# A Mamba stage: the product with C moved from VectorE to TensorE transposes and ScalarE's scaled copies

## The diff under test

The products with C leave VectorE. After a unit's scan TensorE transposes its states in four quarters (each of two blocks of 128 tokens, both channel tiles) into two PSUM banks (`stage`). There time lies on the partitions, so a C value is a per-partition scalar, and ScalarE copies the blocks back to SBUF with C as the scale (`weigh`). TensorE transposes them once more, with accumulation in `yps` (`back`). C comes in a transposed form (`ct`) by small matmuls. The product with D becomes matmuls with a diagonal matrix (`skip`), and the gate becomes one VectorE product. In ScalarE's order the decays of unit u+1 stand ahead of the copies of unit u-1, and the projections come after both. Projections now pass through the two `stage` banks in pieces of 512, and `plan` puts them in other units, often several in one. ScalarE's table that holds both the exponential and the logarithm is loaded by hand after each group of Silu.

The diff, cut to its core:

```diff
-            if prev:
-                at[2].append(("out", 2))
-                at[5].append(("fuse",))
-            for u, use in zip((1, 3, 4, 6, 7), prep(1)):
-                at[u].append(use)
-            for u, use in zip((8, 9, 11, 12), prep(2)):
-                at[u].append(use)
+            if prev:
+                at[1] += items("out", 2)
+                at[4] += items("fuse")
+            at[2] += items("xi", 1) + items("xi", 2) + items("z", 1) + items("z", 2)
+            at[6] += items("xp", 1)
+            at[8] += items("ct", 1) + items("dt", 1)
+            at[10] += items("xp", 2)
+            at[11] += items("ct", 2) + items("dt", 2)
+            at[12] += items("z")
             if nxt:
-                for u, use in zip((13, 14, 15, 16, 17, 18, 19, 21, 22, 24), FIRST):
-                    at[u].append(use)
-            at[18].append(("out", 0))
-            at[26].append(("out", 1))
+                at[13] += items("turn")
+                at[14] += items("xi")
+                at[15] += items("xp")
+                at[16] += items("ct")
+                at[17] += items("dt", 0, (0, 1))
+                at[21] += items("dt", 0, (2, 3))
+            at[18] += items("out")
+            at[26] += items("out", 1)
...
         @block.scalar
+            def weigh(n, bank, u, i):
+
+                s, v = scale_of(u)
+                act.wait_ge(s_ready, n + 1)
+                for h, at, q, t in blocks(s, v, i):
+                    cut = slice(h * DI, (h + 1) * DI)
+                    ins = nc.scalar.activation(weighed[:, i, cut], stage[bank][:, cut], ACT.Copy,
+                                               scale=ct[s][:, t // P, q:q + 1])
+                ins.then_inc(s_taken, 1)
...
-                    for use in at.get(u, []):
...
-                        consume(n, use, row, parity_of(use, k), fresh)
...
                     if u + 1 < NU:
                         decays(b, u + 1, not prev and u == 0)
                     elif nxt:
                         decays(b + 1, 0, False)
+                    for i in range(QUART if full else 0):
+                        weigh(n, bank, pu, i)
+                        n, bank = n + 1, 1 - bank
+                    for x, use in enumerate(at[u]):
...
+                        consume(n, bank, use, row_of(use, b), (1 - k) if later else k, fresh)
+                        if silu_ends(at[u], x):
+                            nc.scalar.preload_act_table_set("natural_log_exp_and_others")
...
         @block.vector
-                    dve.wait_ge(s_c, i + 1)
-                    dve.wait_ge(s_scan, i + 1)
-                    nc.vector.tensor_tensor(hb[:, r], hb[:, r], cps[:].unsqueeze(1).to_broadcast([P, DT2, UW]),
-                                            ALU.mult).then_inc(s_g, 1)
...
         @block.tensor
+            def turn(n, bank, u, i):
+
+                s, v = scale_of(u)
+                pe.wait_ge(s_taken, n - 1)
+                for h, at, q, t in blocks(s, v, i):
+                    for d in range(DT2):
+                        to = h * DI + d * P
+                        ins = nc.tensor.transpose(stage[bank][:, to:to + P], hb[:, u % 2, d, at:at + P], g.ident[:])
+                ins.then_inc(s_ready, 1)
+
+            def back(n, b, u, i, k, reused):
...
+                pe.wait_ge(s_taken, n + 1)
+                for h, at, q, t in blocks(s, v, i):
+                    for d in range(DT2):
+                        ins = nc.tensor.matmul(yps[:, d, t:t + P], weighed[:, i, h * DI + d * P:h * DI + (d + 1) * P],
+                                               g.ident[:], start=False,
+                                               stop=(q == ST - 1 and (t + P) % min(HALF, LEN[s]) == 0),
+                                               is_transpose=True)
...
+                    if full:
+                        pe.wait_ge(s_scan, b * NU + u)
+                        turn(n, bank, pu, 0)
+                        turn(n + 1, 1 - bank, pu, 1)
+                    if u + 1 < NU:
+                        pe.wait_ge(s_u, b * NU + (u + 1))
+                        spread(b, u + 1)
...
+                    if full:
+                        turn(n + 2, bank, pu, 2)
+                        back(n, pb, pu, 0, pk, reused)
+                        turn(n + 3, 1 - bank, pu, 3)
+                        back(n + 1, pb, pu, 1, pk, reused)
+                        lag = [(n + 2, pb, pu, 2, pk, reused), (n + 3, pb, pu, 3, pk, reused)]
+                        n = n + QUART
+                    for x, use in enumerate(at[u]):
+                        produce(n, bank, use, row_of(use, b), (1 - k) if use[:2] in NEXT_ROW or use[:2] in PREV_ROW else k,
+                                False)
+                        n, bank = n + 1, 1 - bank
+                        if lag:
+                            back(*lag.pop(0))
+                    for one in lag:
+                        back(*one)
```

More of the change, by code:

```diff
@@ L1420, in mamba_phase @@
         NU = sum(UNITS)
+        PIECES = [DT2 * t // HALF for t in LEN]
         conv_w = sb("conv_w", [P, SCALES, TAPS, DI])
@@ L1440, in mamba_phase @@
               for s in range(SCALES)]
[L1441 to L1442 removed]
+        sz = [sb(f"sz{s}", [P, DT2, LEN[s]]) for s in range(SCALES)]
         dt_ = [sb(f"dt{s}", [P, DT2, LEN[s]]) for s in range(SCALES)]
         dtx = [sb(f"dtx{s}", [P, DT2, LEN[s]]) for s in range(SCALES)]
+        yg = sb("yg", [P, DT2 * SEQ])
         bc_f = sb("bc_f", [P, SEQ])
         bc = [sb(f"bc{s}", [P, LEN[s]], BF16) for s in range(SCALES)]
+        ct = [sb(f"ct{s}", [P, LEN[s] // P, ST]) for s in range(SCALES)]
         t_exp = sb("t_exp", [P, UW])
@@ L1461, in mamba_phase @@
         work = ps("work", [P, UW])
-        cps = ps("c", [P, UW])
+        stage = [ps(f"stage{k}", [P, HALF]) for k in range(2)]
         yps = ps("y", [P, DT2, UW])
@@ L1501, in mamba_phase, with items @@
         block = ctx.enter_context(nc.Block())
[L1503 to L1507, removed]
+        FOLDS = SCALES + SCALES * DT2 + 2
+        def items(kind, s=0, js=None):
+            if js is None:
+                js = range({"turn": 2, "fuse": 2, "ct": 1, "xp": -(-LEN[s] // HALF),
+                            "out": -(-LEN[s] // HALF)}.get(kind, PIECES[s]))
+            return [(kind, s, j) for j in js]
+        START = (items("turn") + items("xi") + items("xp") + items("ct") + items("dt"))
         def plan(prev, nxt):
@@ L1538, in batches, with blocks, unit_before @@
         def batches(main, eng):
-            main(0, 0, len(FIRST), plan(False, True), False, True)
+            odd = len(START) + N_FIRST
+            main(0, 0, len(START), len(START) % 2, FIRST, False, True)
             with eng.Fori(0, (BATCH - 2) // 2) as i:
[L1542 to L1552, removed]
+                main(i * 2 + 1, 1, use_base(i * 2 + 1), odd % 2, FULL, True, True)
+                main(i * 2 + 2, 0, use_base(i * 2 + 2), (odd + N_FULL) % 2, FULL, True, True)
+            main(LAST, LAST % 2, use_base(LAST), (odd + N_FULL * (LAST - 1)) % 2, FINAL, True, False)
         def piece(s, j):
             at = j * HALF
[L1557 to L1563, removed]
+            wd = min(HALF, LEN[s])
+            return [(c, (at + c) // LEN[s], (at + c) % LEN[s], wd) for c in range(0, HALF, wd)]
+        def blocks(s, v, i):
+            out = []
+            for h in range(2):
+                at = (2 * i + h) * P
+                out.append((h, at, v * NS[s] + at // LEN[s], at % LEN[s]))
+            return out
+        def unit_before(b, u):
+            return (b, u - 1) if u else (b - 1, NU - 1)
         split_no = lambda b, s: b * 3 + (s + 1)
@@ L1709, in finish, with main @@
                 nc.gpsimd.tensor_tensor(hl[:, k], hl[:, k], hh[:], ALU.add).then_inc(s_h3, 1)
-            def main(b, k, base, at, prev, nxt):
+            def main(b, k, base, odd, at, prev, nxt):
                 for u in range(NU):
-                    for use in at.get(u, []):
-                        if use == ("out", 2):
-                            interpolate(b - 1, 2, False if prev else True)
-                        elif use == ("out", 1):
+                    for use in at[u]:
+                        kind, s, j = use
+                        row = row_of(use, b)
+                        if use == ("out", 2, 0):
+                            interpolate(b - 1, 2, not prev)
+                        elif use == ("out", 1, 0):
                             interpolate(b, 1, not prev)
-                        elif use[0] == "fuse":
+                        elif use == ("fuse", 0, 1):
                             rstd(b - 1)
[L1720 to L1724, removed]
+                        elif kind == "xp" and j == -(-LEN[s] // HALF) - 1:
+                            split(row, s, s > 0 and not prev)
+                        elif kind == "dt" and (j % 2 or s == 2):
+                            softplus(row, s, j // 2 if s == 0 else 0, 1 - k if s == 0 else k, s > 0 and not prev)
```

(190 more changed lines are left out.)

311 lines of the change are left out of this document (128 added, 183 removed).

## The computation

```python
xi, z = jnp.split(x @ in_w.T, 2, axis=-1)
xc = silu(conv_b + sum(xpad[:, k:k + T, :] * conv_w[:, k] for k in range(D_CONV)))
dt, Bm, Cm = jnp.split(xc @ xp_w.T, [dtr, dtr + D_STATE], axis=-1)
dt = softplus(dt @ dt_w.T + dt_b)
A = -jnp.exp(A_log)
def step(h, inp):
    dt_t, B_t, C_t, x_t = inp
    h = h * exp(dt_t[:, :, None] * A) + (dt_t * x_t)[:, :, None] * B_t[:, None, :]
    return h, einsum('bds,bs->bd', h, C_t)
y = ys + xc * D_skip
return y * silu(z) @ out_w.T
```

## Where the time went without the edit

| | |
|---|---|
| time, median of 3 runs | 11603.24 us (11601.45 to 11609.74) |
| profiled execution, its own time | 11604.7 us |
| its span in the profile | 11602.9 us |
| TensorE busy, whole span | 8842.1 us (76%) |
| VectorE busy | 7011.9 us (60%) |
| ScalarE busy | 4374.9 us (38%) |
| GpSimd busy | 4613.6 us (40%) |
| from 6000 to 7000 us, within the Mamba stage: TensorE, VectorE, ScalarE, GpSimd busy | 697.6, 930.9, 457.7, 693.0 us |

### One profiled run, no edit

One profiled execution on the slowest core, in us unless ns is written; L12 is line 12 of the kernel. 1 busy time (PEld: TensorE's weight loads), 2 busy tenths in 40 slices (PEclk: granted clock), 3 DMA queues, 4 the chain that ended last, 5 costly groups with the idle time before them and its releaser, 6 DMA issues. The chain is left out here.

```text
span 11602.9 us, 109722 instructions
## 1 busy us (share of the span) xinstructions
PE 8842.1 (76%) x35105; PEld 4559.2 (39%) x35105; DVE 7011.9 (60%) x8170; ACT 4374.9 (38%) x5655; POOL 4613.6 (40%) x2514
## 2 busy tenths in 40 slices
PE   5578888888999931766676766666766759999999
PEld 4422222222376620333333333333333326666666
DVE  2266666666322122999999999999999972222222
ACT  1124444444411201444444444444444423333333
POOL 7601100111143045577676777777777730000000
PEclk6579999999866965888888888888888879999999
DMA  2221122222000221000000000000000000000000
GB/s 87 59 34 31 24 34 31 34 34 34 10 18 15 68 70 57 0 4 4 4 4 4 4 4 4 4 4 4 4 1 4 4 21 8 9 7 9 7 9 8
DMA packets 211102, 225.40 MB, mean 19 GB/s; under 512 B 29193, under 2 KB 163505, under 8 KB 210248
## 3 DMA queue, kind: packets, MB, share of 16 engines
q1 hardware_dynamic: 182008, 169.50, 6.9%
q0 software_dynamic: 28672, 50.72, 1.5%
HBM read 139.32 MB, written 88.87 MB: 20 GB/s over the span
## 5 line engine op out<-in xcount | busy, mean ns | idle before, releaser
L1914 DVE TENSOR_TENSOR_SCAN m_hb<-m_da,m_hb 128x2048 f32<-128x2048 f32 x448 | 2137.8, 4772 | 52.2 <-DVE m_hb L1906 3.4
L2021 PE MATMUL m_y<-m_hb,g_ident 128*128 128x512 f32 (+1 forms) x4096 | 2020.2, 634 | 37.4 <-DVE m_dtx L1857 33.3
L656 DVE TENSOR_REDUCE a_tops<-a_work 128x1 f32<-128x512 f32 x2048 | 1279.6, 684 | 435.5 <-PE a_work L743 420.4
L593 ACT ACTIVATE a_pt<-a_score 128x1024 f32<-128x1024 f32 x1024 | 1036.6, 1023 | 1330.7 <-PE a_score L770 1327.8
L1810 ACT ACTIVATE m_da<-m_dt,m_decay 128x1023 f32<-128x1023 f32 (+2 forms) x1536 | 1096.3, 781 | 910.3 <-DVE m_hb L1914 574.6
L2021 PEld LDWEIGHTS m_y<-m_hb,g_ident 128*128 128x128 f32 x4096 | 912.7, 227 | 834.4 <-issue 682.2
L2248 DVE SCALAR_TENSOR_TENSOR t_h<-t_down,t_comb,t_h 128x128 f32<-128x128 f32 x1024 | 288.4, 345 | 1573.1 <-PE t_down L2304 1573.1
L1906 DVE TENSOR_TENSOR m_hb<-m_work,m_dtx 128x2048 f32<-128x2048 f32 x448 | 1023.3, 2284 | 307.6 <-PE m_work L2009 168.2
L1919 DVE TENSOR_TENSOR m_hb<-m_hb,m_c 128x2048 f32<-128x2048 f32 x448 | 1025.1, 2288 | 46.7
L2009 PE MATMUL m_c<-m_bc,m_pick 128*128 128x512 bf16 (+1 forms) x1024 | 328.7, 422 | 936.3 <-DVE m_hb L1919 936.2
L2294 PE MATMUL t_up<-t_xt,t_up_w 128*128 128x512 f32 x2048 | 971.8, 619 | 69.4 <-ACT t_hid L2179 69.4
(11 more groups left out here) (283 smaller groups left out, 12461.9 us busy)
## 6 DMA issues: line engine op xcount, KB each, us to landing
part_rows<-a_parts SPq DMA_DIRECT2D x32, 768.0 KB, 3.7
a_qs<-part_rows SPq DMA_DIRECT2D x96, 256.0 KB, 8.8
a_ks<-part_rows SPq DMA_DIRECT2D x96, 256.0 KB, 8.9
slots_x<-e_zeros SPq DMA_DIRECT2D x20, 512.0 KB, 4.8
x_rows<-slots_x SPq DMA_DIRECT2D x16, 640.0 KB
slots_y<-x_outs SPq DMA_DIRECT2D x16, 640.0 KB, 4.5
first_layer_out<-g_h SPq DMA_DIRECT2D x16, 512.0 KB, 3.3
m_hl<-first_layer_out SPq DMA_DIRECT2D x16, 512.0 KB, 4.0
```

The costliest lines, as they stand in the source:

```text
L593: nc.scalar.activation(pt[:, s % RING, :], score[s % 2][:], ACT.Exp, scale=HD ** -0.5).then_inc(s_exp, 1)
L656: ins = nc.vector.tensor_reduce(tops[:, c, col:col + 1], work[:, cols], AX_X, ALU.max)
L1914: nc.vector.tensor_tensor_scan(every, da[:, r].rearrange("p d c -> p (d c)"), every, 0.0, ALU.mult, ALU.add).then_inc(s_scan, 1)
L2021: ins = nc.tensor.matmul(yps[:, d, c:c + wd], g.ident[:], hb[:, u % 2, d, at:at + wd], start=(v == 0 and m == 0), stop=(v == UNITS[s] - 1 ...
```

## Forecast, written ahead of the run

VectorE was taken to set the Mamba stage's pace, 9.3 us for each of 448 units; 1,025 us saved less 500 for GpSimd less 240 for stalls gave a gain of about 285 us: 11,320 us, range 10,850 to 11,720.

## On the chip

Slower: a run takes 1.9% more time than it did.

The kernel became slower: 11831.34 us (11824.11 to 11834.53) against 11605.4 us (11601.45 to 11609.74), a ratio of 1.0194 with a 95% interval from 1.0176 to 1.0211.

What follows compares the result with a forecast made beforehand.

Steps and rivals of the forecast that it cites:

- C's product off VectorE: Mamba stage: removing C's product, 2.29 us in each of 448 units, from VectorE saves at most 1,025 us.
- TensorE and ScalarE have the throughput: Per Mamba unit: TensorE's transposes about 4.9 us, ScalarE at most 6.6 us, both below the 7.1 us VectorE keeps.
- GpSimd takes back 500 us by holding the scan: Mamba units beside softplus, estimated as half: a second GpSimd step holds each scan about 2.2 us, giving back 500 us.
- Stalls of 15 us a row: Mamba stage: softplus blocks waiting for one another and bursts of convolution products cost 15 us a row, 240 us.
- The strongest way to the other side: ScalarE, held by unfinished softplus, delays copies; transposes stop, VectorE stalls 40 us a row more: about 11,960 us; slower had 0.24.

## Review

### Why the prediction was wrong

The prediction was 11,320 us, a gain of 285 us: 1,025 us for C's product, less 500 us that GpSimd would take back by holding the scan, less 240 us of new stalls. Measured was 11,831 us, a loss of 226 us. The step that failed is the term for stalls: VectorE's waits for the new path rose by 1,423 us where the sum had 240. The 500 us for GpSimd were wrong as well, the other way.

**The main cause.** VectorE now waits for ScalarE's queue. A unit's states can be overwritten only when the last transposes have read them. These need a free PSUM bank, and the banks come free by ScalarE's copies. In ScalarE's order the copies stand behind the next unit's exponentials, and behind any projection or softplus piece of the unit before; with two buffers of states VectorE can run ahead by one unit. (A third buffer was not tried.) Its idle time before the product with B rose from 307.6 to 1,576.9 us, 1,269 us more, which is more than the 1,025 us that C's product had cost. Shown by experiment: with nothing changed but ScalarE's order, the copies put ahead of the exponentials, the kernel took 11537.29 us, 294 us less, and was 0.6% faster than the kernel before (ratio 0.9936, 0.9919 to 0.9952). So the order alone is more than the whole loss, and the rest of the change is by itself a small gain. It is not all of the idle time: 1,214.9 us of it before the product with B are left with the copies first.

**What else the stalls hold.** The other large part comes through the same queue, from softplus. Its blocks share one set of scratch buffers, so ScalarE, which reads a block's input into them, must wait until GpSimd is done with the block before. ScalarE's groups of these reads, before and after:

```profile
L1775 ACT ACTIVATE m_t_exp<-m_work,m_cols 128x1024 f32<-128x1024 f32 (+2 forms) x96 | 72.8, 758 | 398.7 <-PE m_work L1988 246.9 <-POOL m_dtx L1655 151.8
```

```profile
L1787 ACT ACTIVATE m_t_exp<-m_stage,m_cols 128x512 f32<-128x512 f32 (+1 forms) x128 | 81.1, 634 | 601.7 <-POOL m_dtx L1673 556.9 <-PE m_stage L2020 44.7
```

The wait for GpSimd (m_dtx) went from 151.8 to 556.9 us, in two waits a row, and while ScalarE stands in it no copies are made. It is 563.5 us with the copies first, and 5.1 us with nine of softplus's eleven GpSimd steps left out. That edit gave 683 us in the changed kernel against 373 us in the kernel before, so 310 us of it came with the change (by single runs): by itself, too, more than the loss. The blocks' places moved as well. Before they stood at least five units apart, about 46 us at 9.3 us a unit; now two of them follow the block before after three and four units, some 20 and 27 us at 6.6 us a unit, and a long block keeps GpSimd about 44 us (from 7080.72 to 7124.41 us in the trace after). No run put the blocks further apart again, so what their places alone cost is not shown.

The convolution is the third part: leaving out three of its four taps gave 291 us. It was not taken out of the kernel before, so how much of that came with the change is not known. Neither softplus nor the convolution is new work. My reading is that before, VectorE had C's product to do while they ran, and that now they stand ahead of transposes or copies in the order of TensorE or ScalarE; no run tests that by itself. Spreading the projections over seven units in place of three gave nothing (11893.48 us, 62 us more). That run also had four more table changes a row, 162 us of ScalarE's time, so a gain by the spreading of 100 us at most could hide in it.

**Where the sum failed, point by point.**

- C's product off VectorE, 1,025 us: right. A unit without a wait takes 6.63 us from product to product, where product, scan and product with C took 9.3.
- TensorE and ScalarE have the throughput: right as an average, and of no use. Eight copies took 3.27 us, as priced by eight exponentials (3.28). What was missed is the latency: once ScalarE is free again, the wait ends only after the decays, the first copies and then, on TensorE, three groups of transposes in turn, 6.2 us, against 3.7 us with the copies first.
- GpSimd takes back 500 us by holding the scan: wrong. The scan's mean went from 4,772 to 4,729 ns. The mechanism is in the traces, but it was there before in nearly the same size: without nine of softplus's steps the scan's mean falls to 4,565 ns in the kernel before and to 4,487 in the changed one. The sum let a late GpSimd step hold the next scan for want of C's product; the product with B is room enough at times: in the trace after, a step begun within a scan (at 7099.88 us, 6.66 us long) ended 2.6 us after it, and the next scan still took 4.42 us.
- Stalls of 15 us a row: the term that decided, sized at a sixth. The idle time before the product with B and before the gate rose by 1,269 and 154 us, 1,423 us in all or 89 us a row. The sum had weighed softplus's waits and the convolution's 28 us a row and let most of them hide; but VectorE can run ahead by one unit only, and of the convolution a piece is paid nearly in full (18 us a row of TensorE's time left out, 18 us gained).
- The strongest way to the other side was named rightly, ScalarE held by softplus so that the copies and the transposes stop, and its 11,960 us was nearer than the forecast. That it came so near is partly luck: it had the stalls at 55 us a row where 89 were measured, and kept the 500 us for GpSimd that did not come. It left out the exponentials between that wait and the copies.

The differences between the two traces give the measured loss. VectorE's busy and idle groups in the Mamba stage, in us: C's product -1,025; idle before the scan and before C's product -84; idle before B's product +1,269; idle before the gates +154; the gates' own work -90 (the skip product went to TensorE); the scan -19; the residual sum that moved to TensorE and ScalarE, with its wait, -39; the two normalisations and the wait for the fused statistics +69. Together +235 us, against a span longer by 224.8 us.

### What to carry to other kernels

Work moved off the busiest engine to two half-idle ones gains only if the new path is short from the moment the busy engine needs it; price the chain that frees its buffer, in queue order, and not the shares of busy time. In an in-order queue put first what another engine's next step waits for: here the copies, for with the exponentials behind them the scan waited 150 us more and the product 362 us less. Before moving work, ask what ran beside it and how far apart users of one scratch buffer stand once the units are shorter: in the changed kernel nine of softplus's steps cost 310 us more than before.

### What the runs showed of the hardware

The normalisation of the next row's input on VectorE, eight instructions of 128x128 a row, went from 67.0 us in all to 146.0 us with the change; in one row of the trace after, the eight take 10.25 us with softplus steps of GpSimd running all the while. (The normalisation of the fused rows, which meets other steps now, went the other way, from 101.8 to 67.1 us.) Its groups before and after:

```profile
L1848 DVE TENSOR_SCALAR m_xn<-m_hl,g_mean,g_rstd 128x128 f32<-128x128 f32 x128 | 67.0, 595 | 0.0
```

```profile
L1890 DVE TENSOR_SCALAR m_xn<-m_hl,g_mean,g_rstd 128x128 f32<-128x128 f32 x128 | 146.0, 1221 | 0.0
```

With nine of softplus's eleven GpSimd steps left out it took 61.8 us in the changed kernel and 34.2 us in the kernel before. So not only the scan and GpSimd hold each other up. The Trainium skill, "SBUF — State Buffer", section "Who interferes with whom", says that VectorE and GpSimd share a pair of ports as an exclusive lock, that a VectorE instruction with two SBUF inputs contends with a GpSimd instruction that reads SBUF, and that `tensor_scalar` can contend too, since it can enter a two-port mode. The times agree with it (6.26 us against 2.37 for a GpSimd step begun within a scan and outside one, in the trace before; 1,221 against 595 ns here); the ports themselves are in no trace.

After a long wait TensorE's granted clock was low. Two stretches of the trace after, one of mostly transposes without a long wait, one at the end of a VectorE wait of 17.95 us (stretch and its us; busy us of PE, PEld, DVE, ACT and POOL; then PEclk, DMA share, GB/s):

```profile
6914.00:6922.00 8.00, 5.94 (x51) 5.43 (x52) 7.97 (x9) 5.90 (x11) 0.00 (x0) 1.00 0.00 0
...
7130.00:7136.00 6.00, 3.67 (x17) 3.67 (x18) 0.81 (x1) 4.65 (x12) 5.64 (x3) 0.50 0.01 3
```

It is 1.00 (2.4 GHz) in the first and 0.50 (1.2 GHz) in the second; before it TensorE had stood idle for 13.27 us, done ten instructions, and stood idle for 3.37 us more. Four transposes in a row then take 1.06 to 1.12 us in place of 0.60 to 0.66, at the moment when VectorE waits for them. What the low clock cost the kernel in all was not measured.
